# ScalarE copies the slots that a sorting step leaves alone, in a graph network kernel

## What was changed

VectorE keeps the exchanges of every step behind the first one. The copies of these steps go to ScalarE: VectorE raises `stage_begun` ahead of its exchanges, ScalarE waits for it, makes the copies and raises `passed` for each, and VectorE waits for all of them at the end of the step. A step without copies has no such signals. The first step, which reads the gathered rows, is as before. So that ScalarE knows the capacity of each unit, its loop goes level by level now, and it reads the first column of each level from `tiles_of`; as it knows the capacity, it works out the weights of `cap` slots instead of those of the stream's largest capacity. ScalarE works out the weights of a unit ahead of its copies.

```diff
@@ emit_sort and the plan of a tile
+        def of_tile(level):
+
+            cap, groups = FLOW[level]
+            stages, first, end = sort_plan(below(cap), cap)
+            if groups == 1:
+                return stages, [], first, end
+            in_lane = sort_plan(0, cap // groups, range(cap // groups))[0]
+            return in_lane, stages[len(in_lane):], first, end
@@ ScalarE
+                def pass_on(stages, src, dst, width):
+
+                    for _, _, _, passing in stages:
+                        copied = [(slot_view(dst, window, 0, width), slot_view(src, window, 0, width))
+                                  for part in passing for window in windows(part)]
+                        if copied:
+                            get(act, stage_begun)
+                            for to, of in copied:
+                                nc.scalar.copy(to, of).then_inc(passed, 1)
+                        src, dst = dst, src
...
-                            nc.scalar.activation(st.distance[:, j * len(TAUS) + i, :], up[:, 0:st.most_cap], ACT.Abs,
+                            nc.scalar.activation(st.distance[:, j * len(TAUS) + i, 0:cap], up[:, 0:cap], ACT.Abs,
...
                     get(act, act_step, st.n_weights)
                     act.sem_inc(st.weights_ready, 1)
-                    if st is singles:
-                        with act.If(u >= narrow_from):
-                            with act.If(u < narrow_to):
-                                move_parts()
...
+                    in_lane, merged, _, _ = of_tile(level)
+                    wide = st.together * C
+                    pass_on(in_lane[1:], slots[0], slots[1], wide)
+                    if groups > 1:
+                        move_parts()
+                        pass_on(merged, slots[1], slots[0], wide // groups)
...
                 for st in STREAMS:
-                    for_tiles(act, st.most_units, st.count_all(act), lambda u: unit(st, u), False)
+                    for level, column in zip(st.levels, columns[st.name]):
+                        for_tiles(act, st.most_of(level), st.count(act, level),
+                                  lambda u: unit(st, level, u, column), False)
@@ VectorE
+                def exchange(stages, src, dst, width):
+
+                    for k, lows, highs, passing in stages:
+                        n = sum(len(windows(part)) for part in passing)
+                        if n:
+                            dve.sem_inc(stage_begun, 1)
+                        done(*emit_stage(v, src, dst, width, k, lows, highs, []))
+                        if n:
+                            get(dve, passed, n)
+                        src, dst = dst, src
+                    return src, dst
...
-                    src, dst = emit_sort(v, done, slots[0], slots[1], wide, of_lane[1:])
+                    src, dst = exchange(of_lane[1:], slots[0], slots[1], wide)
...
-                        src, dst = emit_sort(v, done, slots[1], slots[0], width, stages[len(of_lane):])
+                        src, dst = exchange(merged, slots[1], slots[0], width)
```

More of the change, by code:

```diff
@@ L164, in build @@
     NL = len(LEVELS)
-    AT_QUADS, AT_TOTALS, AT_NARROW, AT_FIRST, AT_END = NL, NL + NQ, NL + NQ + 2, NL + NQ + 4, NL + NQ + 5
+    AT_QUADS, AT_FROM, AT_FROM_QUADS, AT_END = NL, NL + NQ, 2 * NL + NQ, 2 * (NL + NQ)
     TILES = MOST_TILES + 2
@@ L748, in _ @@
                 take(dve, "x1_stored", 16)
-        nodes_at = sb("nodes_at", [P, TOGETHER * 4 ** 5 + 4 * TOGETHER], I32)
+        nodes_at = sb("nodes_at", [P, 1024], I32)
         with ExitStack() as bctx:
@@ L917, in _ @@
                 done(v.tensor_scalar(shift_by[:], shift_by[:], quads_end[:, last:last + 1], None, ALU.add))
+                done(v.tensor_copy(tiles_of[:, AT_FROM:AT_FROM_QUADS], shift_by[:]),
+                     v.tensor_tensor(jump_by[:], quads_end[:], four[:], ALU.subtract))
                 done(v.tensor_tensor(shift_by[:], shift_by[:], four[:], ALU.subtract),
-                     v.tensor_tensor(jump_by[:], quads_end[:], four[:], ALU.subtract))
+                     v.tensor_copy(tiles_of[:, AT_FROM_QUADS:AT_END], jump_by[:, QUADS]))
                 done(v.tensor_tensor(jump_by[:], jump_by[:], shift_by[:], ALU.subtract),
                      v.tensor_copy(tiles_of[:, 0:NL], total[:]),
[L922 to L927, removed]
+                     v.tensor_scalar(tiles_of[:, AT_QUADS:AT_FROM], four[:, QUADS], 1.0 / TOGETHER, None, ALU.mult))
                 done(*[v.memset(shift_by[:, i:i + 1], float(TILES + (i - len(FLOW)) * LIST_COLS))
@@ L966, in emit_find, with slot_view @@
                     done(v.match_replace(keys, found[:, bass.ts(r, 8)], keys, 0.0))
+        def slot_view(buf, window, ahead_by, width):
+            first, blocks, apart, runs, step_, n = window
+            first += ahead_by
+            ap = buf[:].unsqueeze(1)
+            if blocks > 1:
+                ap = buf[:].rearrange("q (b w) -> q b w", w=apart * width)
+                ap = ap[:, first // apart:first // apart + blocks, :]
+                first %= apart
+            if runs > 1:
+                at = first - first % step_
+                ap = ap[:, :, at * width:(at + runs * step_) * width].rearrange("q b (g w) -> q b g w", g=runs)
+                return ap[:, :, :, (first - at) * width:(first - at + n) * width]
+            return ap[:, :, first * width:(first + n) * width]
         def emit_stage(v, src, dst, width, k, lows, highs, passing, src_from=0):
             def view(buf, window, ahead_by):
[L971 to L982, removed]
+                return slot_view(buf, window, ahead_by, width)
             def pieces(ap, window):
@@ L1065, in count, with column_of @@
                 return eng.value_load(tiles_of[0:1, at:at + 1], min_val=1, max_val=self.most_of(level))
-            def count_all(self, eng):
-                at = AT_TOTALS + (self.together == 1)
-                return eng.value_load(tiles_of[0:1, at:at + 1], min_val=1, max_val=self.most_units)
+            def column_of(self, eng, level):
+                at = level + (AT_FROM_QUADS - QUADS.start if self.together > 1 else AT_FROM)
+                return eng.value_load(tiles_of[0:1, at:at + 1], min_val=0, max_val=MOST_TILES)
             def place(self):
@@ L1115, in build @@
                     "turned_free0", "turned_free1"))
+            stage_begun, passed = (wctx.enter_context(nc.semaphore(n)) for n in ("stage_begun", "passed"))
             PART = MAX_FLOW // FLOW_GROUPS
@@ L1160, in _, with take_ids @@
             def _(act):
[L1161 to L1166, removed]
+                def take_ids(st, column):
+                    nc.scalar.copy(st.ids[:], nodes_at[:, bass.ds(column, st.together)]).then_inc(st.ids_ready, 1)
+                def pass_on(stages, src, dst, width):
[7 more added lines that the diff above has]
+                        src, dst = dst, src
                 def hold_record(st):
@@ L1176, in keys_are_in, with unit @@
                     act.sem_inc(st.keys_ready, 1)
-                def unit(st, u):
+                def unit(st, level, u, column):
+                    cap, groups = FLOW[level]
                     keys_are_in(st)
@@ L1186, in unit @@
                     get(act, st.keys_free)
-                    take_ids(st, u + 2)
+                    take_ids(st, column + (u + 2) * st.together)
                     for j in range(st.together):
                         for i in range(len(TAUS)):
-                            nc.scalar.activation(st.distance[:, j * len(TAUS) + i, :], up[:, 0:st.most_cap], ACT.Abs,
+                            nc.scalar.activation(st.distance[:, j * len(TAUS) + i, 0:cap], up[:, 0:cap], ACT.Abs,
                                                  bias=st.record[:, j, POSITION + i:POSITION + i + 1]).then_inc(
@@ L1195, in unit @@
                         for i, wt in enumerate(QWEIGHTS):
-                            nc.scalar.activation(st.weights[:, j * len(TAUS) + i, :],
-                                                 st.distance[:, j * len(TAUS) + i, :], ACT.Relu, scale=-wt,
+                            nc.scalar.activation(st.weights[:, j * len(TAUS) + i, 0:cap],
+                                                 st.distance[:, j * len(TAUS) + i, 0:cap], ACT.Relu, scale=-wt,
                                                  bias=wt_tiles[:, i:i + 1]).then_inc(act_step, 1)
@@ L1225, in move_parts @@
                     act.sem_inc(part_moved, 1)
+                columns = {st.name: [st.column_of(act, level) for level in st.levels] for st in STREAMS}
                 for st in STREAMS:
-                    take_ids(st, 0)
+                    take_ids(st, columns[st.name][0])
                 for st in STREAMS:
@@ L1233, in _ @@
                     get(act, st.keys_free)
-                    take_ids(st, 1)
+                    take_ids(st, columns[st.name][0] + st.together)
                 for st in STREAMS:
```

(7 more changed lines are left out.)

## What the kernel has to compute

```python
def _weighted_nanquantile_agg(x, valid):
    vals = jnp.where(valid[..., None], x[:, None, :, :], big)
    sv = jnp.sort(vals, axis=2)
    m = valid.sum(-1)
    mf = m.astype(x.dtype)
    agg = jnp.zeros_like(x)
    for tau, wt in zip([0.25, 0.5, 0.75], [0.25, 0.5, 0.25]):
        pos = jnp.clip(tau * (mf - 1.0), 0.0)
        lo = jnp.floor(pos).astype(jnp.int32)
        hi = jnp.ceil(pos).astype(jnp.int32)
        frac = (pos - lo.astype(x.dtype))[..., None]
        q = gather(lo) * (1.0 - frac) + gather(hi) * frac
        agg = agg + wt * q
    return jnp.where((m > 0)[..., None], agg, 0.0)
...
x = _layernorm(x + _L0_gnn_ref(x, adj, L0_gnn_weight, L0_gnn_bias), axis=-1)
x = _layernorm(x + _L1_gnn_ref(x, adj, nodemask, ...), axis=-1)
```

## Baseline

| | us |
|---|---|
| median of 3 runs | 3297.49 (3291.26 to 3297.87) |
| the profiled execution, its own time | 3289.75 |
| its span in the trace | 3287.7 |
| VectorE (DVE) busy | 2575.2 (78%) |
| GpSimd (POOL) busy | 1523.9 (46%) |
| TensorE (PE) busy | 678.0 (21%) |
| ScalarE (ACT) busy | 537.1 (16%) |
| VectorE's exchanges, from slots to slots | 942.6, 1234 operations |
| VectorE's copies, from slots to slots | 220.7, 574 operations |

### One profiled run, no edit

The page is one execution under the profiler, slowest core; times in us unless marked ns, Lnnn a source line. Parts: engine busy times, 40 slices in busy tenths (PEclk is TensorE's granted clock), DMA queues, the critical chain, the costliest instruction groups (busy, mean ns, idle before and its releaser), DMA issues. The chain is left out here.

```text
span 3287.7 us, 16611 instructions
## 1 busy us (share of the span) xinstructions
PE 678.0 (21%) x2668; PEld 313.2 (10%) x2668; DVE 2575.2 (78%) x4172; ACT 537.1 (16%) x1073; POOL 1523.9 (46%) x1347
## 2 busy tenths in 40 slices
PE   5787777773200000000000000000030000000006
PEld 2333323331100000000000000000010000000004
DVE  5777778877787786776776583999969898988876
ACT  3555545441200000001001000000000000000102
POOL 0000000000078777777777777820722665475541
PEclk8998888896755555555555555555565555555556
DMA  3221121201011111111111111000000000010003
GB/s 111 86 86 63 58 77 66 86 29 32 18 37 31 34 34 35 35 36 35 47 35 36 38 26 27 17 7 1 21 7 10 18 18 19 19 24 25 23 21 77
DMA packets 113700, 123.76 MB, mean 38 GB/s; under 512 B 72117, under 2 KB 72400, under 8 KB 113634
## 3 DMA queue, kind: packets, MB, share of 16 engines
q0 software_dynamic: 45504, 59.69, 7.7%
q1 hardware_dynamic: 68130, 63.46, 5.8%
HBM read 99.66 MB, written 23.66 MB: 38 GB/s over the span
## 5 line engine op out<-in xcount | busy, mean ns | idle before, releaser
L1003 DVE TENSOR_TENSOR slots<-slots 128x768 f32<-128x768 f32 (+16 forms) x1234 | 942.6, 821 | 47.9 <-ACTq L1224 31.2
L1271 POOL DMA_INDIRECT gathering_qa<-x_rows,nbr_qa x360 | 407.3, 1132 | 109.7 <-issue 105.7
L529 PE MATMUL wide_ps<-slots,z 128*64 128x512 f32 x768 | 376.1, 641 | 114.7 <-DVEq L625 98.5
L1271 POOL DMA_INDIRECT gathering_sa<-x_rows,nbr_sa x290 | 354.4, 1222 | 88.4 <-issue 86.5
L1271 POOL DMA_INDIRECT gathering_sb<-x_rows,nbr_sb x284 | 325.2, 1145 | 86.5 <-issue 84.4
L1142 PE MATMUL turned_ps<-slots,shift_lanes 128*128 128x512 f32 x64 | 29.6, 625 | 1533.5 <-remote 1533.5
L515 POOL TENSOR_TENSOR rstd<-var,power 128x8 f32<-128x8 f32 x8 | 13.1, 1637 | 690.2 <-DVEq L728 690.2
L1271 POOL DMA_INDIRECT gathering_qb<-x_rows,nbr_qb x236 | 229.7, 973 | 71.9 <-issue 67.0
L1008 DVE COPY slots<-slots 128x256 f32<-128x256 f32 (+15 forms) x574 | 220.7, 423 | 0.0
L964 DVE MAX8 found<-keys_s 128x8 f32<-128x1024 f16 x102 | 125.3, 1228 | 69.7 <-remote 66.1
L964 DVE MAX8 found<-keys_q 128x8 f32<-128x1024 f16 x112 | 137.5, 1228 | 45.5 <-remote 29.5
(11 more groups left out here) (240 smaller groups left out, 2040.6 us busy)
## 6 DMA issues: line engine op xcount, KB each, us to landing
slots<-in_adj SPq DMA_DIRECT2D x8, 4096.0 KB, 12.8
key_rows<-key_out SPq DMA_DIRECT2D x8, 2048.0 KB, 7.0
gathering_qa<-x_rows,nbr_qa POOLq DMA_INDIRECT x360, 2.4
gathering_sa<-x_rows,nbr_sa POOLq DMA_INDIRECT x290, 2.5
gathering_sb<-x_rows,nbr_sb POOLq DMA_INDIRECT x284, 2.5
gathering_qb<-x_rows,nbr_qb POOLq DMA_INDIRECT x236, 2.4
x_sb<-in_x SPq DMA_DIRECT2D x8, 256.0 KB, 2.7
xT_sb<-in_xT SPq DMA_DIRECT2D x8, 256.0 KB, 3.6
```

The costliest lines, as they stand in the source:

```text
L529: mm = nc.tensor.matmul(wide_ps[0:C, bass.ts(g, 512)], z[:, j, :], adjT_sb[:, j, bass.ts(g, 512)], start=(j == 0), stop=(j == T - 1))
L1003: ops += [v.tensor_tensor(*three, op) for three in zip(*(pieces(ap, window) for ap in (view(dst, window, to), view(src, window, -src_from) ...
L1271: pool.indirect_dma_start(st.gathering[part][:, at * C:(at + 1) * C], None, x1_rows, bass.IndirectOffsetOnAxis(ap=st.nbr[part][:, j * st.h ...
```

## On the chip

Change in run time: -2.3%.

The changed kernel took 3219.19 us (median of 4 runs, 3217.73 to 3219.57), the kernel before 3296.27 us beside it. The ratio is 0.9774 with a 95% interval of 0.976 to 0.9789: 77 us less. The profiled execution has a span of 3217.3 us, 70.4 us less than the one of before.

A forecast was written before the change was run, and what follows sets the result against it. The prediction took GpSimd to set the pace in the quads and VectorE in the singles. Copies leaving, less overhang and handshake, 134 - 15 - 50 = 69 us, gave 3297.5 - 69 = 3228 us, between 3195 and 3268.

The forecast's parts named there:

- The quads would give nothing, or at most some 10 us: Quads: GpSimd sets the pace, so moving 91.3 us of copies gains 0, at most some 10 us through quicker GpSimd issues.
- 134 us of copies would leave the path in the singles: Singles: VectorE nearly always ends last, so 134 of 225.3 us of copies leave the path if ScalarE finishes before the exchanges.
- The handshake would cost 0.25 us at each of about 200 steps, 50 us: Singles' steps with copies: VectorE's signal at the start and wait at the end add an estimated 0.25 us each, 50 us.
- ScalarE's late copies would cost 15 us: Small tiles, steps exchanging few slots and copying many: ScalarE ends after VectorE's exchanges, an estimated 15 us in all.
- The sum: Singles: 134 us of copies leaving, less 15 of overhang and 50 of handshake, gives 69 us gained.
- the gain would lie in the large tiles: Singles: most of the 69 us gained in the large tiles, whose copies are long, little in the small ones.
- The strongest way to the other side: Handshake exposed at nearly every step, 0.7 us each: 200 steps cost 140 us, time about 3318 us; chance of slower 0.06.

## Review

### Why the prediction was right, though its terms were not

**The outcome and its cause.** 3228 us was forecast, between 3195 and 3268, and 3219.19 was measured, a gain of 77 us. The main cause is that VectorE sets the pace where the single tiles are sorted, and 398 copies left it there: that stretch fell from 1200.4 to 1129.5 us, and VectorE's busy time in it from 1029.6 to 912.7. With the rest of the change in place but the copies on VectorE, the kernel took 3304.37 us, no gain at all.

**The quads would give nothing, or at most some 10 us.** The direction held and the size came out a little above: GpSimd does set the pace there, and VectorE's wait for the gathered rows grew from 196.6 to 220.2 us, as copies taken out of a stretch with slack lengthen the wait. Still the stretch got 13.7 us shorter. The mechanism named for it, quicker issues of GpSimd beside an idler VectorE, is the one that the runs show: the 360 issues of the first half's gathers took 407.3 us before and 395.6 us after, 11.7 of the 13.7; what the other 2 us are is not shown. With the copies of the quads back on VectorE they took 407.8 us again, and the stretch 1087.2.

**134 us of copies would leave the path in the singles.** This term was too large. With neither copies nor signals that stretch took 1088.7 us, against 1201.6 with the copies on VectorE: 112.9 us. Busy times of neighbouring operations on VectorE overlap in the records. Before the change the exchanges at 2872.32 us, 3.32 us long, are recorded to end at 2875.64, and the copy behind them starts at 2875.55, as this part of VectorE's timeline shows:

```profile
2872.32 3.32 DVE L1003 TENSOR_TENSOR slots<-slots 128x896 f32<-128x896 f32 x4 [0.15 <-DVE slots L1003]
2875.55 0.94 DVE L1008 COPY slots<-slots 128x448 f32<-128x448 f32 x2
2876.53 1.83 DVE L1003 TENSOR_TENSOR slots<-slots 128x768 f32<-128x768 f32 x2
```

So taking a copy out saves less than its busy time. The copies behind the first step were busy 133 of the 134 us, but without them VectorE was busy 913.6 us in the stretch instead of 1029.4, 116 less. The 17 us between are 0.08 us for each of 203 steps, in line with the 0.09 us of these lines. The other 3 us went into longer waits, above all the one for gathered rows at the start of the first tile: 49.9 us with the copies and 53.6 without. The prediction read, in the lines on the merge of the 256-slot tile before the change, 0.04 us between exchanges and copies; it lies between the copies and the next exchanges, and the copies there start 0.09 us before the exchanges are recorded to end (2433.53 against 2426.59 + 7.03 = 2433.62).

**The handshake would cost 0.25 us at each of about 200 steps, 50 us.** The count was right, 203, and the price too high. With signals but nobody copying the stretch was 31.0 us longer than with neither, 0.153 us a step. The estimate leaned on a wait for ScalarE that came last, 0.3 us behind ScalarE's end. Where ScalarE has answered early, the trace mostly shows 0.18 us between two steps, where 0.04 stood before.

**ScalarE's late copies would cost 15 us.** They cost 9.8 us: 1129.5 us with the copies behind the signals against 1119.7 without. They are where a step exchanges little and copies much, as was forecast: 1.58 us of copies beside 0.43 us of exchanges in a 36-slot tile. The two 36-slot tiles make up 5.1 of the 9.8 us.

**The sum.** 134 - 15 - 50 = 69 us was forecast for the singles, and 112.9 - 9.8 - 31.0 = 72.1 us came of it. Two terms were wrong by about 20 us each, and in opposite ways, so that the sum came so near was in part luck. That the gain would lie in the large tiles held: the tiles of 128, 256 and twice 60 slots gave 44 of the 71 us (17.1, 11.1 and 15.8), and the 17-slot tile gave none: without copies and signals it took 21.5 us, the signals gave back 1.5 and ScalarE's late copies 1.7. Its unit, from one hand-over to the next, was 24.61 us before:

```profile
3153.39 0.20 DVE L1341 COPY nbr_sa<-nbr_next_s 128x64 int32<-128x64 int32 x1 [0.29 <-remote]
...
3178.00 0.20 DVE L1341 COPY nbr_sa<-nbr_next_s 128x64 int32<-128x64 int32 x1 [2.79 <-remote]
```

and 24.73 us after:

```profile
3075.58 0.20 DVE L1355 COPY nbr_sa<-nbr_next_s 128x64 int32<-128x64 int32 x1 [0.28 <-remote]
...
3100.31 0.20 DVE L1355 COPY nbr_sa<-nbr_next_s 128x64 int32<-128x64 int32 x1 [3.18 <-remote]
```

**The strongest way to the other side** was a handshake of 0.7 us exposed at nearly every step. It was 0.153 us.

**What was not forecast.** Two stretches in which nothing is sorted got longer. In the front VectorE waits 5.4 us more for ScalarE, which now reads the first column of every level before it hands out the first list of nodes; every run that keeps this loop shows a wait of 18.3 to 18.5 us there. The chart of waits of VectorE between 850 and 990 us says before (us in total, times, longest)

```profile
DVE found L964 <- ACTq L1176: 13.1, 3, 10.3
```

and after

```profile
DVE found L961 <- ACTq L1194: 18.5, 3, 15.8
```

The tail is 7.6 us longer. The same 224 matrix multiplications there were busy 53.96 us before and 71.39 us after: TensorE's granted clock, as a share of full speed, was 0.64 on average in the tail of the profiled execution of before, where it rose on the way (0.50 up to 3221.5 us, 0.87 between 3237.5 and 3253.5; from 3205.5 to 3221.5 us TensorE was busy 10.6 us, and 10.9 in the same place after, where no rise followed), and stayed at 0.50, the level of 1.2 GHz, after. At that level TensorE is busy all the time from 3143.5 to 3191.5 us, and sets the pace. The stretch of each profile (us; then busy us of TensorE, its weight loads, VectorE, ScalarE and GpSimd, the clock, the DMA share and GB/s), before

```profile
3189.50:3287.70 98.20, 53.96 (x224) 36.90 (x224) 53.51 (x90) 16.84 (x16) 14.11 (x9) 0.64 0.30 65
```

and after

```profile
3111.50:3217.30 105.80, 71.39 (x224) 47.49 (x224) 53.50 (x90) 16.96 (x16) 14.11 (x9) 0.50 0.34 61
```

The run with the copies back on VectorE has the same tail, 106.7 us at 0.50, so this is not the work of the copies. In the other runs with the new loop TensorE's clock was 0.50 there too. Whether the rest of the change brings it about or only the one profiled execution of before had it better is not settled, but the second is likelier. That execution took 3289.75 us, 7.7 us less than the median of its kernel. And the run with the copies back on VectorE was only 6 to 8 us slower than the kernel before, less than front and tail together (5.0 and 8.5 us) would make it.

### What to carry to other kernels

Work that a saturated engine does beside its main work, and that needs none of its results within the step, can go to an idle engine even though that one is slower at it (308.0 us for what took 220.7), as long as it ends inside the main work; count one handshake a step, here 0.15 us, against what leaves, and so move long pieces and leave short ones (the tiles of 20 to 28 slots gained 1.3 to 3.3 us of 33 to 50 each, the one of 17 nothing). Price what leaves by the distance of starts around it, not by its busy time: 133 us of busy copies held the stretch up for 113. Ask first where the engine is the one that others wait for: the same move was worth 71 us in the singles, and 14 in the quads, by way of another engine.

### What the runs showed of the hardware

An operation of VectorE with two inputs in SBUF can hold up an indirect DMA's issue on GpSimd, and the reduction here does not. In the timeline of the kernel before, with both engines (start us, duration):

```profile
1050.89 2.82 DVE L1379 TENSOR_TENSOR slots<-slots,weight_q 128x2560 f32<-128x2560 f32 x1
1051.49 3.05 POOL L1271 DMA_INDIRECT gathering_qa<-x_rows,nbr_qa  x1 [0.30 <-issue]
1053.85 4.54 DVE L1385 TENSOR_REDUCE agg_q<-slots 128x256 f32<-128x2560 f32 x1
1054.84 0.94 POOL L1271 DMA_INDIRECT gathering_qa<-x_rows,nbr_qa  x1 [0.30 <-issue]
1056.08 0.96 POOL L1271 DMA_INDIRECT gathering_qa<-x_rows,nbr_qa  x1 [0.30 <-remote]
```

The issue that begins 0.6 us into the multiplication takes 3.05 us and ends 0.83 us after it; those beside the reduction take 0.94 and 0.96 us. Not every issue beside an exchange is held up: one that began at 2812.93 us of the changed kernel, 1 us into 3.44 us of exchanges, took 0.94 us. The mean of the quads' first gathers went with VectorE's load: 1133 ns with the copies on VectorE, 1099 with them on ScalarE, 1083 with the signals alone and 1076 with neither. It stayed above 0.94 us in all of them, as the exchanges, also of two inputs in SBUF, were in all of them. The Trainium skill, in "SBUF — State Buffer", section "Who interferes with whom", says that VectorE and GpSimd share a pair of ports, that a VectorE operation with two SBUF inputs contends with a GpSimd instruction that reads SBUF, and that a reduction does not contend. The 3.05 us against 0.94 agree with that. The same section says that a copy in a two-port mode holds the pair as well. This trace has a place that agrees, in the 128-slot tile before the change:

```profile
2062.31 2.37 DVE L1008 COPY slots<-slots 128x2048 f32<-128x2048 f32 x2
2063.95 1.53 POOL L1271 DMA_INDIRECT gathering_sa<-x_rows,nbr_sa  x1 [0.30 <-issue]
2064.71 1.22 DVE L1003 TENSOR_TENSOR slots<-slots 128x1024 f32<-128x1024 f32 x1
```

The issue begins 0.73 us before the copies end and takes 1.53 us. It ends 0.80 us behind them, nearly as far as the one above ended behind its multiplication, and in the middle of the next exchange. The 407.8 against 395.6 us of issues, with the quads' copies on VectorE or on ScalarE, go the same way.
